# Attention units of an adaLN transformer layer: row maximum and exponential in halves of keys, normalisation and transposes of P later

## The chip, the cores and the metric

The kernel runs on all 8 cores of one Trainium2 chip. Each core computes one half (1024 rows) of one of the four sequences, and nothing is exchanged between cores. The metric is the device time of the slowest core in microseconds (us); less is better.

## What is computed

One layer: layer norm with a modulation by the conditioning vector, attention with 16 heads of 128 and rotary positions, an output projection with a gated residual, a second modulated norm, and a feed-forward with ternary weights and activations rounded to 8 bits. The change lies in the attention alone:

```python
h = _layernorm(x) * (1 + ca) + sa                     # x: 4 x 2048 x 2048
q, k, v = proj(wq), proj(wk), proj(wv)                # 16 heads of 128
q, k = apply_rope(q, k, sin, cos)
att = jnp.einsum('bhqd,bhkd->bhqk', q, k) * (1.0 / math.sqrt(HD))
att = jax.nn.softmax(att, axis=-1)
y = jnp.einsum('bhqk,bhkd->bhqd', att, v)
x = x + ga * (y.transpose(0, 2, 1, 3).reshape(b, t, c) @ wo.T)
h = _layernorm(x) * (1 + cb) + sb
h = silu(bitlinear(h, w1)) * bitlinear(h, w2)         # ternary weights, 8192 wide
x = x + gb * bitlinear(h, w3)
```

The scale of a ternary weight is the mean of the absolute values of the whole matrix, so w1 and w2 have to be read once in full before the feed-forward begins.

## The kernel before

The program is written by hand for each engine, with semaphores between them; every engine runs its list in order. The stages are: norm and transposition of the sequence with the projections of head 0 (to about 249 us), the attention (to about 1251 us), output projection, second norm and quantisation (to about 1397 us), the two first products of the feed-forward (to about 2303 us), and the third.

**Units.** The attention consists of 128 units (NU), 16 heads of 8 blocks of 128 queries. Unit u is block i = u % 8 of head h = u // 8. In a unit TensorE makes the scores of 128 queries against 2048 keys, four matmuls of 512 keys into PA, which is one buffer of four PSUM banks (`scores`, line 1262). VectorE finds the row maximum of all 2048 (line 715) and multiplies it by the scale (718); ScalarE computes the exponential in one instruction from PA into `pex`, one of two buffers, and the row sum with it (1052). VectorE inverts the sum (725) and multiplies P by it (728). TensorE transposes P in 16 pieces into PB (`transpose_p`, line 1273), VectorE copies them to `ptr` in two instructions (`copy_t`, 702). P·V is made for pairs of units (an item "AV", `weigh_values`, line 1224), ScalarE copies the result out, and SP stores it to DRAM.

**Order.** TensorE's list for unit u is scores(u), transposes of unit u-1, and two items (lines 1294 to 1299). scores(u) waits until the exponential of u-1 has read PA (1267). VectorE's list for u is maximum and bias of u, copies of the transposes of u-1, reciprocal and scaling of u (after the exponential of u), and the sums of weights (713 to 733).

**Items.** `unit_items(u)` (line 37) places the other work of TensorE by hand: in heads 0 to 11 the four K tiles and two Q tiles of the next head and four tiles of V of the next group of four heads; in heads 12 to 14 only K and Q; in head 15 none. "a" stands for a P·V, "m0" and "m1" for rows of the modulation (`mod_rows`, VectorE adds them up in `add_row`). Items take two PSUM banks in turn; ScalarE empties them (`evict`), and TensorE waits for that (`bank_wait`, 1201). GpSimd turns K and Q by their positions (`rotate`, 474), and scores of a head's first unit wait for all six of its tiles (1265).

**DMA.** Beside this 256 chunks of w1 and w2 (128 x 1024 fp32) go through a ring of four buffers; SP issues the load of chunk n+4 when chunk n is summed up (lines 332 to 336), two thirds of the sums are ScalarE's (1044), one third VectorE's (710), each at the end of its engine's list for a unit (`ABS_AT`). GpSimd issues the loads of K, Q and modulation weights into a ring of five (`load_piece`, 451; `PIECES_AT` puts each a unit behind the item that frees its buffer), of V's weights (`load_wv`) and, from unit 98, of the output projection's (`load_wo`). SP stores Y of pair p at its step u = 2p + 4 (337 to 342), behind the loads of that step.

## Time and profile before

| | |
|---|---|
| time, 3 runs | 2785.65, 2896.55 (median), 2980.31 us |
| profiled execution | 2783.56 us |
| its span, slowest core | 2782.0 us (core 7; the fastest core 2759.8) |
| TensorE busy in the span | 2463.0 us (89%) |
| VectorE busy | 1874.0 us (67%) |
| ScalarE busy | 1484.3 us (53%) |
| GpSimd busy | 812.3 us (29%) |
| granted clock, mean by core | 0.971 to 0.979 |

How to read it: the span goes from the first to the last instruction of the slowest core, and the time is that with what lies around it. Busy time is that of the engine's instructions and leaves out waits; matmuls overlap, so that a busy TensorE need not be at its peak. PE is TensorE, PEld its weight loads, DVE VectorE, ACT ScalarE, POOL GpSimd, SP the engine that only issues DMAs. The granted clock is a share of 2.4 GHz and has two levels, 0.5 and 1. An arrow names who ended an idle time or a wait.

### The profile page before, as it was taken

To read this page: it belongs to the slowest core of one execution; us is meant where nothing else is said; L and a number is where in the kernel's file an instruction comes from. 1 tells how busy PE (TensorE), PEld (TensorE's weight loads), DVE (VectorE), ACT (ScalarE), POOL (GpSimd) and SP (SyncE) were. 2 spreads that over 40 slices of the span, in tenths; PEclk is the share of its full clock that TensorE was granted. 3 is DMA by queue.
4 is the path that set the end of the run, shared out by engine and by line. 5 is a ranking of instruction groups with operands and counts; after the bars stand their busy time and mean duration, and the time that the engine had idled before them with its cause. 6 is when DMAs were issued, how large, how long until landed. Compare 5 with 4: busy or idle time off the path is not lost.

```text
span 2782.0 us, 41129 instructions; the slowest of 8 cores (2759.8 to 2782.0 us)
## 1 busy us (share of the span) xinstructions
PE 2463.0 (89%) x14000; PEld 1221.2 (44%) x14000; DVE 1874.0 (67%) x2236; ACT 1484.3 (53%) x1817; POOL 812.3 (29%) x685
## 2 busy tenths in 40 slices
PE   1189999999999988859799999999999988899998
PEld 1144555445555544434344444444444443344443
DVE  3574776777767776766857777777777769944343
ACT  0034555555555564425866666666666657832432
POOL 0034665555556656610012222222222220000000
PEclk9999999999999999889999999999999999999999
DMA  9964887978797789664457666767667665465663
GB/s 174 200 187 113 209 201 196 220 203 219 211 241 197 199 227 234 152 151 166 149 188 230 228 228 227 236 226 239 228 227 228 226 197 167 129 206 161 201 211 107
DMA packets 155949, 552.25 MB, mean 199 GB/s; under 512 B 17360, under 2 KB 25168, under 8 KB 150112
## 3 DMA queue, kind: packets, MB, share of 16 engines
q1 hardware_dynamic: 136160, 465.73, 50.7%
q0 software_dynamic: 19584, 83.89, 18.6%
q8 instruction: 115, 1.88, 0.3%
q14 instruction: 90, 0.74, 0.1%
HBM read 612.71 MB, written 20.74 MB: 228 GB/s over the span
## 4 chain that ended last, share of the span: by engine, by line
PE 62%; DVE 12%; DMA 11%; issue 6%; ACT 5%; another core or an unknown queue 2%; POOL 1%; SPq 0%; DVEq 0%; ACTq 0%; POOLq 0%
PE PA L1343 16%; PE PC L1219 8%; PE PC L1343 8%; PE PB L1343 8%; DMA absr<-w 7%; PE PC L1212 4%; PE PA L1404 4%; DVE nm L715 3%; PE PA L1269 3%; DVE qt L907 3%; PE PC L1404 2%; PE PB L1404 2%; PE PB L1279 2%; ACT pex L1052 2%; PE PC L1233 2%
## 5 line engine op out<-in xcount | busy, mean ns | idle before, releaser
L832 DVE TENSOR_SCALAR tern<-wld 128x1024 bf16<-128x1024 f32 x384 | 372.2, 993 | 393.8 <-ACT wld L1120 280.9
L1120 ACT ACTIVATE wld<-wld,cst,rws 128x1024 f32<-128x1024 f32 x384 | 463.5, 1232 | 215.4 <-DMA wld<-w 213.5
L1343 PE MATMUL PA<-q,tern 128*128 128x512 bf16 x2048 | 449.6, 380 | 6.4 <-DVE tern L836 4.8
L1052 ACT ACTIVATE pex<-PA,nm 128x2048 bf16<-128x2048 f32 x128 | 251.6, 1966 | 312.5 <-DVE nm L718 312.3
L1219 PE MATMUL PC<-h_sb,wrg 128*128 128x512 bf16 x1536 | 367.9, 395 | 44.5 <-ACT yst L1022 29.7
L531 POOL TENSOR_TENSOR sqacc<-sqacc,ubuf 128x1024 f32<-128x1024 f32 x64 | 194.9, 3046 | 697.7 <-ACT ubuf L1131 697.7
L715 DVE TENSOR_REDUCE nm<-PA 128x1 f32<-128x2048 f32 x128 | 292.6, 2286 | 72.1 <-PE PA L1269 71.4
L1343 PEld LDWEIGHTS PA<-q,tern 128*128 128x128 bf16 x2048 | 200.5, 98 | 250.0 <-issue 9.8
L1219 PEld LDWEIGHTS PC<-h_sb,wrg 128*128 128x128 bf16 x1536 | 151.4, 101 | 226.3 <-issue 79.1
L1212 PE MATMUL PC<-wvb,h_sb 128*128 128x512 bf16 x1024 | 232.4, 381 | 6.7 <-DMA wvb<-wv 6.2
L1044 ACT ACTIVATE absr<-absr 128x1024 f32<-128x1024 f32 x171 | 179.9, 1055 | 101.9 <-DMA absr<-w 101.8
L483 POOL TENSOR_TENSOR rt<-raw,sinT 32x512 f32<-32x512 f32 x96 | 118.0, 1229 | 384.7 <-ACT raw L1008 376.8
L1343 PE MATMUL PB<-q,tern 128*128 128x512 bf16 x1024 | 226.2, 379 | 0.0
L1343 PE MATMUL PC<-q,tern 128*128 128x512 bf16 x1024 | 226.2, 379 | 0.0
L1269 PE MATMUL PA<-ksb,qsb 128*128 128x512 bf16 x512 | 137.1, 392 | 55.5 <-ACT pex L1052 45.0
L1404 PE MATMUL PA<-tern,hff 128*128 128x512 bf16 x768 | 174.1, 379 | 2.7 <-DVE tern L836 1.8
L705 DVE COPY ptr<-PB 128x1024 bf16<-128x1024 bf16 x256 | 164.8, 685 | 2.4 <-PE PB L1279 1.5
L1279 PE MATMUL PB<-idb,pex 128*128 128x128 bf16 x2048 | 145.3, 228 | 20.1 <-DVE pex L728 19.6
L1279 PEld LDWEIGHTS PB<-idb,pex 128*128 128x128 bf16 x2048 | 130.0, 102 | 66.7 <-issue 56.0
L1155 ACT ACTIVATE ubuf<-ubuf 128x1024 f32<-128x1024 f32 x64 | 67.6, 1057 | 171.3 <-DVE ubuf L876 171.3
L1343 PEld LDWEIGHTS PB<-q,tern 128*128 128x128 bf16 x1024 | 100.4, 98 | 120.7
L1343 PEld LDWEIGHTS PC<-q,tern 128*128 128x128 bf16 x1024 | 100.4, 98 | 120.4
(205 smaller groups left out, 3392.4 us busy)
## 6 DMA issues: line engine op xcount, KB each, us to landing
wld<-w SPq DMA_DIRECT2D x512, 512.0 KB, 5.4
absr<-w SPq DMA_DIRECT2D x256, 512.0 KB, 8.1
wrg<-wmr POOLq DMA_DIRECT2D x64, 512.0 KB, 11.6
mring<-wmc POOLq DMA_DIRECT2D x8, 2048.0 KB, 49.6
xrg<-x SPq DMA_DIRECT2D x16, 1024.0 KB, 18.5
wrg<-wk POOLq DMA_DIRECT2D x16, 512.0 KB, 10.1
wrg<-wq POOLq DMA_DIRECT2D x16, 512.0 KB, 14.1
wvb<-wv POOLq DMA_DIRECT2D x16, 512.0 KB, 11.1
```

What stands on the lines that cost most here:

```text
L531: e.tensor_tensor(out=sqacc[:, :], in0=sqacc[:, :], in1=ubuf[:, :], op=ALU.add).then_inc(p_sq)
L715: e.tensor_reduce(out=nm[:, u % 4:u % 4 + 1], in_=PA[:, :], axis=AX.X, op=ALU.max, negate=True).then_inc(v_max)
L832: e.tensor_scalar(out=part(tn, hf, 1024), in0=weights(tau, hf), scalar1=MAGIC, scalar2=-1.0, op0=ALU.subtract, op1=ALU.max).then_inc(v_t)
L1044: e.activation(out=buf, in_=buf, func=AF.Abs, accum_out=accw[:, n:n + 1]).then_inc(a_abs)
L1052: e.activation(out=part(pex, u % 2, 2048), in_=PA[:, :], func=AF.Exp, bias=nm[:, 4 + u % 4:5 + u % 4], scale=SCALE_S, accum_out=lsum[:, u ...
L1120: e.activation(out=weights(tau, hf), in_=weights(tau, hf), func=AF.Identity, scale=rws[:, col:col + 1], bias=cst[:, 2:3]).then_inc(a_mg)
L1212: i = e.matmul(G[n % 2], h_sb[:, kc * T + t * 128:kc * T + (t + 1) * 128], part(wvb, kc, 512), start=(kc == 0), stop=(kc == NKC - 1))
L1219: i = e.matmul(G[n % 2], part(part(wrg, pc % 5, 2048), kc, 128), h_sb[:, kc * T + t * 512:kc * T + (t + 1) * 512], start=(kc == 0), stop=( ...
L1269: ins = e.matmul(part(PA, kb, 512), part(part(qsb, h % 2, OWN), i, 128), part(part(ksb, h % 2, T), kb, 512), start=True, stop=True)
L1279: i = e.matmul(part(TB[hf], j, 128), part(part(pex, u % 2, 2048), 8 * hf + j, 128), idb[:, :], is_transpose=True)
L1343: i = e.matmul(part(us[f % 2], th, 512), part(tn, kc, 128), q12[:, kc * OWN + th * 512:kc * OWN + (th + 1) * 512], start=(kc == 0), stop=( ...
L1404: i = e.matmul(ACC[tt], hff[:, k3 * OWN + tt * 128:k3 * OWN + (tt + 1) * 128], part(tn, k, 512), start=(k3 == 0), stop=(k3 == NFC - 1))
```

## The change

The row maximum and the exponential of a unit are made in two halves of 1024 keys. PA stays one buffer, but its halves are handed over singly: TensorE reports each half of the scores, the maximum of a half starts then, and the next unit's scores of a half start when that half's exponential is done. The bias comes from the lesser of the two (negated) half maxima, and the row sum from an addition of two half sums. VectorE normalises unit u-1 behind the maximum of unit u, and TensorE transposes the P of unit u-2 right behind the scores of unit u. P·V comes one unit later, projections and modulation rows are placed anew around it, and scores of a head wait at its first unit for K and the first Q tile only, at its fifth for the second. Two more P·V stand after the last unit instead of one.

```diff
--- before.py
+++ after.py
@@ -41,22 +41,22 @@
         g = h // 4 + 1
         p = [("K", h + 1, t) for t in range(4)] + [("Q", h + 1, t) for t in range(2)]
         p += [("V", g, 4 * (h % 4) + t) for t in range(4)]
-        place = {0: (0, 1), 1: (2, "a"), 2: (3, "m0"), 3: (4, "a"),
-                 4: (5, 6), 5: (7, "a"), 6: (8, "m1"), 7: (9, "a")}[i]
+        place = {0: (0, "a"), 1: (1, 2), 2: (3, "a"), 3: (4, "m0"),
+                 4: (5, "a"), 5: (6, 7), 6: (8, "a"), 7: (9, "m1")}[i]
     elif h < 15:
         p = [("K", h + 1, t) for t in range(4)] + [("Q", h + 1, t) for t in range(2)]
-        place = {0: (0, None), 1: (1, "a"), 2: (2, "m0"), 3: (None, "a"),
-                 4: (3, None), 5: (4, "a"), 6: (5, "m1"), 7: (None, "a")}[i]
+        place = {0: (0, "a"), 1: (1, None), 2: (2, "a"), 3: (3, "m0"),
+                 4: (4, "a"), 5: (5, None), 6: ("m1", "a"), 7: (None, None)}[i]
     else:
         p = []
-        place = {0: (None, None), 1: (None, "a"), 2: ("m0", None), 3: (None, "a"),
-                 4: (None, None), 5: (None, "a"), 6: ("m1", None), 7: (None, "a")}[i]
+        place = {0: (None, "a"), 1: ("m0", None), 2: (None, "a"), 3: (None, None),
+                 4: (None, "a"), 5: ("m1", None), 6: (None, "a"), 7: (None, None)}[i]
     out = []
     for w in place:
-        if w is None or (w == "a" and u < 3):
+        if w is None or (w == "a" and u < 4):
             out.append(None)
         elif w == "a":
-            out.append(("AV", (u - 3) // 2, 0))
+            out.append(("AV", (u - 4) // 2, 0))
         elif w == "m0" or w == "m1":
             out.append(("M", 2 * h + (w == "m1"), 0))
         else:
@@ -72,7 +72,7 @@
     ITEMS += [("V", 0, 4 * tg + t) for t in range(4)]
 for u in range(NU):
     ITEMS += [it for it in unit_items(u) if it]
-ITEMS.append(("AV", 63, 0))
+ITEMS += [("AV", 62, 0), ("AV", 63, 0)]
 INDEX = {it: n for n, it in enumerate(ITEMS)}
 FREED = []
 for n, it in enumerate(ITEMS):
@@ -710,27 +710,43 @@
             e.tensor_reduce(out=accw[:, n:n + 1], in_=part(absr, n % 4, 1024), axis=AX.X,
                             op=ALU.add, apply_absolute_value=True).then_inc(v_abs)
 
+        def row_max(u):
+            for hf in range(2):
+                e.wait_ge(pe_s, 2 * u + hf + 1)
+                c = 2 * (u % 2) + hf
+                e.tensor_reduce(out=nm[:, c:c + 1], in_=part(PA, hf, 1024), axis=AX.X, op=ALU.max,
+                                negate=True).then_inc(v_max)
+            e.wait_ge(v_max, 2 * u + 2)
+            c = 2 * (u % 2)
+            e.tensor_scalar(out=nm[:, 4 + u % 4:5 + u % 4], in0=nm[:, c:c + 1],
+                            scalar1=nm[:, c + 1:c + 2], scalar2=SCALE_S, op0=ALU.min,
+                            op1=ALU.mult).then_inc(v_bias)
+
+        def normalise(u):
+            c = 2 * (u % 2)
+            e.wait_ge(a_exp, 2 * u + 2)
+            e.tensor_tensor(out=lsum[:, 4 + u % 2:5 + u % 2], in0=lsum[:, c:c + 1],
+                            in1=lsum[:, c + 1:c + 2], op=ALU.add).then_inc(v_rec)
+            e.wait_ge(v_rec, 2 * u + 1)
+            e.reciprocal(out=lsum[:, 6 + u % 2:7 + u % 2],
+                         in_=lsum[:, 4 + u % 2:5 + u % 2]).then_inc(v_rec)
+            e.wait_ge(v_rec, 2 * u + 2)
+            e.tensor_scalar_mul(out=part(pex, u % 2, 2048), in0=part(pex, u % 2, 2048),
+                                scalar1=lsum[:, 6 + u % 2:7 + u % 2]).then_inc(v_norm)
+
         for u in range(NU):
-            e.wait_ge(pe_s, u + 1)
-            e.tensor_reduce(out=nm[:, u % 4:u % 4 + 1], in_=PA[:, :], axis=AX.X, op=ALU.max,
-                            negate=True).then_inc(v_max)
-            e.wait_ge(v_max, u + 1)
-            e.tensor_scalar_mul(out=nm[:, 4 + u % 4:5 + u % 4], in0=nm[:, u % 4:u % 4 + 1],
-                                scalar1=SCALE_S).then_inc(v_bias)
+            row_max(u)
+            if u >= 2:
+                copy_t(u - 2)
             if u:
-                unit_evict(unit_items(u - 1)[1])
-            if u:
-                copy_t(u - 1)
-            e.wait_ge(a_exp, u + 1)
-            e.reciprocal(out=lsum[:, 4 + u % 4:5 + u % 4],
-                         in_=lsum[:, u % 4:u % 4 + 1]).then_inc(v_rec)
-            e.wait_ge(v_rec, u + 1)
-            e.tensor_scalar_mul(out=part(pex, u % 2, 2048), in0=part(pex, u % 2, 2048),
-                                scalar1=lsum[:, 4 + u % 4:5 + u % 4]).then_inc(v_norm)
-            unit_evict(unit_items(u)[0])
+                normalise(u - 1)
+            for it in unit_items(u):
+                unit_evict(it)
             for n in ABS_AT[u]:
                 if ON_DVE[n]:
                     abs_sum(n)
+        copy_t(NU - 2)
+        normalise(NU - 1)
         copy_t(NU - 1)
 
         e.wait_ge(a_abs, NABS)
@@ -1049,14 +1065,17 @@
             e.wait_ge(v_bias, u + 1)
             if u >= 2:
                 e.wait_ge(pe_t, 2 * u - 2)
-            e.activation(out=part(pex, u % 2, 2048), in_=PA[:, :], func=AF.Exp,
-                         bias=nm[:, 4 + u % 4:5 + u % 4], scale=SCALE_S,
-                         accum_out=lsum[:, u % 4:u % 4 + 1]).then_inc(a_exp)
+            for hf in range(2):
+                c = 2 * (u % 2) + hf
+                e.activation(out=part(pex, 2 * (u % 2) + hf, 1024), in_=part(PA, hf, 1024),
+                             func=AF.Exp, bias=nm[:, 4 + u % 4:5 + u % 4], scale=SCALE_S,
+                             accum_out=lsum[:, c:c + 1]).then_inc(a_exp)
             evict(unit_items(u)[0])
             for n in ABS_AT[u]:
                 if not ON_DVE[n]:
                     abs_sum(n, part(absr, n % 4, 1024), abs_ld[n % 4], 16 * (n // 4 + 1))
         evict(unit_items(NU - 1)[1])
+        evict(("AV", 62, 0))
         evict(("AV", 63, 0))
 
         def stats2(tt):
@@ -1262,13 +1281,16 @@
         def scores(u):
             h, i = u // 8, u % 8
             if i == 0:
-                e.wait_ge(p_kq, 6 * (h + 1))
-            if u:
-                e.wait_ge(a_exp, u)
+                e.wait_ge(p_kq, 6 * h + 5 if h else 6)
+            elif i == 4:
+                e.wait_ge(p_kq, 6 * h + 6)
             for kb in range(4):
+                if u and kb % 2 == 0:
+                    e.wait_ge(a_exp, 2 * u - 1 + kb // 2)
                 ins = e.matmul(part(PA, kb, 512), part(part(qsb, h % 2, OWN), i, 128),
                                part(part(ksb, h % 2, T), kb, 512), start=True, stop=True)
-            ins.then_inc(pe_s)
+                if kb % 2:
+                    ins.then_inc(pe_s)
 
         def transpose_p(u):
             e.wait_ge(v_norm, u + 1)
@@ -1293,10 +1315,12 @@
                     ln_transpose(tg + 1, ((0, 1), (2, 3), (4, 5, 6, 7))[t - 1])
         for u in range(NU):
             scores(u)
-            if u:
-                transpose_p(u - 1)
+            if u >= 2:
+                transpose_p(u - 2)
             item(unit_items(u)[0])
             item(unit_items(u)[1])
+        transpose_p(NU - 2)
+        weigh_values(62)
         transpose_p(NU - 1)
         weigh_values(63)
 
@@ -1317,7 +1341,7 @@
         e.wait_ge(y_ld, 48)
         for b, cnt in enumerate(freed_for([("AV", p, 0) for p in range(60, 64)])):
             e.wait_ge(g_free[b], cnt)
-        e.wait_ge(a_exp, NU)
+        e.wait_ge(a_exp, 2 * NU)
         for tt in range(NTT):
             for c in range(4):
                 if tt == 0:
```

## Rows read from the trace of the kernel before

**Rows 1.** First line of the page.

```profile
span 2782.0 us, 41129 instructions; the slowest of 8 cores (2759.8 to 2782.0 us)
```

**Rows 2.** Stages: length, busy PE, PEld, DVE, ACT, POOL (instructions), clock, DMA share, GB/s.

```profile
249.00:1005.00 756.00, 705.16 (x4768) 384.40 (x4767) 550.99 (x675) 422.61 (x645) 451.69 (x446) 0.98 0.82 210
1005.00:1131.00 126.00, 98.31 (x677) 55.38 (x676) 90.15 (x113) 67.51 (x102) 76.32 (x77) 0.92 0.94 235
1131.00:1190.00 59.00, 49.72 (x340) 28.24 (x339) 41.65 (x53) 25.65 (x37) 38.15 (x40) 0.88 0.56 124
1190.00:1251.00 61.00, 35.16 (x269) 23.71 (x267) 42.08 (x58) 17.85 (x21) 3.73 (x8) 0.78 0.68 145
```

**Rows 3.** The same columns: head 10 units 1 to 3; unit 4 to head 11's first.

```profile
895.00:916.00 21.00, 20.77 (x156) 11.98 (x155) 16.69 (x21) 12.68 (x20) 19.43 (x18) 1.00 0.43 142
916.00:956.00 40.00, 37.30 (x253) 20.19 (x251) 28.71 (x36) 22.99 (x36) 16.84 (x19) 1.00 0.94 241
```

**Rows 4.** Timeline of PE, scores in head 10: start us, us, engine, line, what.

```profile
894.56 1.03 PE L1269 MATMUL PA<-ksb,qsb 128*128 128x512 bf16 x4
...
901.51 1.03 PE L1269 MATMUL PA<-ksb,qsb 128*128 128x512 bf16 x4
...
907.55 1.02 PE L1269 MATMUL PA<-ksb,qsb 128*128 128x512 bf16 x4
...
914.87 1.03 PE L1269 MATMUL PA<-ksb,qsb 128*128 128x512 bf16 x4
...
923.54 1.03 PE L1269 MATMUL PA<-ksb,qsb 128*128 128x512 bf16 x4
```

**Rows 5.** Waits, 249 to 1005 us: us in total, times, longest us.

```profile
ACT absr L1044 <- DMA absr<-w: 90.5, 32, 8.0
...
DVE accw L710 <- DMA absr<-w: 37.5, 13, 5.7
...
PE PC L1219 <- ACT yst L1022: 29.7, 11, 5.2
...
PE PB L1279 <- DVE pex L728: 11.8, 29, 2.4
```

**Rows 6.** Timeline of head 15, and the output projection's start; idle time in brackets.

```profile
1227.50 1.02 PE L1269 MATMUL PA<-ksb,qsb 128*128 128x512 bf16 x4 [1.62 <-ACT pex L1052]
...
1231.14 1.29 DVE L705 COPY ptr<-PB 128x1024 bf16<-128x1024 bf16 x2
1231.34 1.97 ACT L1052 ACTIVATE pex<-PA,nm 128x2048 bf16<-128x2048 f32 x1 [3.70 <-DVE nm L718]
...
1233.50 0.16 DVE L725 RECIPROCAL lsum<-lsum 128x1 f32<-128x1 f32 x1 [1.07 <-ACT pex L1052]
...
1233.54 1.27 PE L1269 MATMUL PA<-ksb,qsb 128*128 128x512 bf16 x4 [3.20 <-ACT pex L1052]
1233.77 0.75 DVE L728 TENSOR_SCALAR pex<-pex,lsum 128x2048 bf16<-128x2048 bf16 x1
1234.43 0.68 DVE L675 TENSOR_TENSOR modacc<-PC,modacc 128x512 f32<-128x512 f32 x1
...
1238.10 2.28 DVE L715 TENSOR_REDUCE nm<-PA 128x1 f32<-128x2048 f32 x1
...
1251.44 7.07 PE L1328 MATMUL PA<-wo,ysb 128*128 128x512 bf16 x32 [0.83 <-ACT ysb L1022]
```

**Rows 7.** Groups by line and shape: busy us, mean ns of one, idle before.

```profile
L1044 ACT ACTIVATE absr<-absr 128x1024 f32<-128x1024 f32 x171 | 179.9, 1055 | 101.9 <-DMA absr<-w 101.8
...
L710 DVE TENSOR_REDUCE accw<-absr 128x1 f32<-128x1024 f32 x85 | 103.0, 1211 | 51.8 <-DMA absr<-w 51.7
```

**Rows 8.** Timeline of POOL: issues of loads in head 1, from unit 4.

```profile
343.03 0.59 POOL L460 DMA_DIRECT2D wrg<-wmr  x1
...
363.47 1.18 POOL L460 DMA_DIRECT2D wrg<-wmr  x2 [6.26 <-PE PC L1247]
```

**Rows 9.** Chain that ended last, in order of time: start us, us, what.

```profile
1429.95 13.81 PE PA L1343 x64
```

## The prediction

> **What bounds the kernel now.** First the page: its span is 2782.0 us [rows 1]; with what lies around it the execution took 2783.56 us. The runs shown are 2785.65, 2896.55 (the median) and 2980.31 us; the profile stands beside the lowest, so the sum is made against 2783.56 and the answer is on that footing, not on the median's.
>
> Then the windows by stage [rows 2]. The change touches only the attention units: heads 0 to 11 (756 us), heads 12 and 13 (126), head 14 (59), head 15 with what follows it (61). TensorE is busy 705 of the 756 us of heads 0 to 11, so there it is nearly the bound; in head 15 it is busy 35 of 61 and is not.
>
> Then the timeline of TensorE in a quiet stretch of head 10 [rows 4]. From score to score, a unit with one projection and one P·V takes 901.51 - 894.56 = 6.95 us, a unit with a row of the modulation 907.55 - 901.51 = 6.04, the next one 914.87 - 907.55 = 7.32 (0.37 more than the same work took before), a unit with two projections 923.54 - 914.87 = 8.67. A head has four, two and two of them: 4 x 6.95 + 2 x 6.04 + 2 x 8.67 = 57.2 us, and twelve heads 687. They take 756: 69 us are lost.
>
> Where: the waits of this stretch [rows 5]. TensorE stands 29.7 us for a bank that ScalarE has not emptied and 11.8 for normalised P (line 728): 41.5. The granted clock is 0.98 [rows 2], about 15 us of the 756. Some 12 are left, 9 of them the 0.37 behind the 24 units with a row. The bank waits have a cause further back: ScalarE sits 90.5 us, VectorE 37.5, before the absolute sums of weight chunks that DMA has not brought [rows 5]. Inside a head the DMA engines are 0.43 busy in units 1 to 3 and 0.94 from unit 4 to the next head's unit 0 [rows 3]; there GpSimd's loads compete with the chunks.
>
> Last, the timeline of head 15, without projections and chunks [rows 6]. Score to score is 1233.54 - 1227.50 = 6.04 us: scores, maximum, bias, exponential, and the next scores wait for all of it. VectorE is idle 1.07 of it, before the reciprocal, so its own work is 6.04 - 1.07 = 4.97.
>
> **The change part by part.** *Two halves.* The maximum of 2.28 us [rows 6] becomes two of 1024 columns. Nearest row: 1211 ns for 1024 columns out of SBUF [rows 7]; half of 2.28 is the lower bound, so 0 to 0.14 more a unit; I take 0.14, for the fixed part of an instruction is paid twice. The exponential of 1.97 becomes two; the nearest row of its size is 1055 ns without a bias pointer [rows 7], so 2 x 1.055 - 1.97 = 0.14, plus a second accumulator read, for which I allow as much again: 0.14 to 0.28 a unit. ScalarE's idle time hides it: it is busy 423 of 756 us [rows 2]. Without that cover it would be up to 128 x 0.28 = 36 us. The small instruction that made the bias takes the lesser half in the same operation: nothing. The sum of the two row sums is new: one one-column instruction with its wait, as reciprocal start to scaling start, 1233.77 - 1233.50 = 0.27 us [rows 6]. VectorE's unit becomes 4.97 + 0.14 + 0.27 = 5.38.
>
> *The loop.* The first maximum starts when two of the four score matmuls are done; 64 matmuls of this size take 13.81 us [rows 9], so that is 0.43 earlier. The next scores start after the first half of the exponential: 1.97 - 1.05 = 0.92 earlier. 6.04 - 0.43 - 0.92 + 0.14 = 4.83 us, under VectorE's 5.38. So in head 15 VectorE sets the unit.
>
> *Normalisation behind the next maximum, transposes two units later.* VectorE no longer waits for the exponential (the 1.07), and TensorE's transposes find P normalised a unit ahead: the 11.8 goes to 0. Late next is VectorE itself: per head 8 x 5.38, six sums of 1.21, two row additions of 0.68 [rows 6], and 37.5 / 12 of waits for chunks are 43.0 + 7.3 + 1.4 + 3.1 = 54.8 us, still under 57.2, but only by 2.4. P·V comes one unit later, its buffers take that, and VectorE's copies still precede it by a unit.
>
> *Placement.* Every projection stays, some in other units; TensorE's sum per head is as before. The second Q tile gets until unit 4. GpSimd's loads move with the items that free their buffers: before, three from the start of unit 4 (343.03), one between, two in unit 6 (363.47) [rows 8]; after, one behind the fourth K tile, two behind the first row, one behind the second Q, and two only at the next head's start. Six in a row become four and two.
>
> *Heads 0 to 11.* Normalised P 11.8 to 0. Of the 12 that are left, 5 gained (0 to 12): the loop is 1.2 shorter. Bank waits 29.7: bounds are 29.7 gained, if the chunks come in time, and 10 lost, if a faster unit meets a fixed delivery; the gap in the loads and the shorter loop speak for the first, the busy DMA engines for the second; I take 14 gained. The clock loss of 15 follows stalls; I take 5 back. Gain 11.8 + 5 + 14 + 5 = 36 us.
>
> By the Trainium skill, "DMA: Bandwidth & Descriptors", section "Issuing engines are not separate DMA queues", transfers issued by SP and by GpSimd run on the same 16 engines and interleave. The trace agrees, with 0.94 busy in the loaded stretch against 0.43; by that rule alone the loaded stretches would not shorten at all, and the sum would be that of the first rival below.
>
> *Heads 12 and 13.* 126 us at 0.94 of the DMA engines [rows 2]: 118 us of transfers, which bounds the gain by 8; I take 4.
>
> *Head 14.* Each unit is the larger of TensorE's and VectorE's work. A projection is 16 matmuls, 13.81 / 4 = 3.45 us, so a unit with one and nothing else takes 8.67 - 3.45 = 5.22, and P·V 6.95 - 5.22 = 1.73. The units are 6.95, 5.38, 6.95, 6.04, 6.95, 5.38, 6.08, 5.38 = 49.1, plus 3 for its last late chunk: 52 against 59. Gain 7, between 4 and 10.
>
> *Head 15 and the end.* 7 x (6.04 - 5.38) = 5 gained. From the last maximum to the output projection are 1251.44 - 1238.10 = 13.3 us [rows 6]. Afterwards VectorE has one more pair of copies (1.29) and one more scaling (0.27 + 0.75) between the last maximum and the last scaling, and waits for transposes there (5.22 - 3.45 - 0.86 for four score matmuls = 0.9), where it waited 1.07 for the exponential [rows 6]: 1.29 + 1.02 + 0.9 - 1.07 = 2.1. I take 2 lost, 0 to 3.
>
> Sum: 36 + 4 + 7 + 5 - 2 = 50. 2783.6 - 50 = **2734 us**. Its own range is 2712 to 2756.
>
> **The rivals.** *Delivery sets the pace (0.25).* For it: 0.94. Against it: the loads now have a gap, and a quiet unit has room. Then only quiet units gain: 24 x 0.37 = 9, nothing in heads 12 and 13, 5 in head 14, 5 in head 15, less 2: 2783.6 - 17 = 2767 us.
>
> *All stalls go (0.18).* The shorter loop and the gap together carry TensorE over every late chunk: 756 falls to 687 + 5, 64 gained, with 8, 10, 5 and 1 lost: 2783.6 - 86 = 2698 us. Against it: 90.5 us of ScalarE's waits end by DMA, and ScalarE still empties the banks behind the same sum.
>
> *Slower: SP's queue (0.06).* The store of Y for pair p stands in SP's program at unit 2p + 4. P·V of that pair used to run a unit before; now it is the last item of that unit, and the next chunk loads are queued behind the waiting store. If a slot becomes free before that eviction, its load starts later by the P·V and its copy, at least 1.73 us; 60 stores, of which 40 / 61 fall in loaded stretches [rows 3], give 60 x 0.66 x 1.73 = 68 us, less the 17 above: 2783.6 + 51, and with the eviction itself (a few us over all) 2840 us. It decides where VectorE frees a slot while ScalarE is held by a late chunk; otherwise ScalarE copies Y before its own next sum, and the store waits for nothing that the loads would not wait for too. That is why it is small.
>
> *It does not do what it says (0.06).* The halves start no earlier because TensorE always still has projections before the next scores, and normalisation had been early enough: 705 of 756 busy speaks for it, head 15 and the 11.8 against. 2784, within 10.
>
> **How the numbers follow.** The forecast has 0.45. About 2% is what a measurement of this kernel can tell from no change: 2728 or less is faster, 2839 or more slower. Faster is the 0.18 and some 0.4 of the forecast's 0.45: 0.36. Slower is the 0.06 of SP's queue and a little for VectorE's thin 2.4 us: 0.07. Same is the rest, 0.57. The range from 2697 to 2778 leaves out half of the 0.18, most of the last rival and the slower one: 0.2.
>
> **What would show it.** Right: no wait of TensorE for line 728's successor; VectorE's wait for the exponential gone; score to score near 5.4 in head 15; a head of 57 to 60 us. DMA rival: ScalarE's waits for chunks as large as 90 us or larger, DMA over 0.9 in heads 0 to 11 as a whole. SP's queue: longer waits at the chunk sums in even units, chunk loads issued right behind the store. Wrong I am if VectorE has no idle time in heads 0 to 11, for then its 5.38 was too small, or if the maximum of half a row costs well over 1.21 us.

## The result and the profile after

The changed kernel takes 2767.6 us (median of eight executions), the kernel before 2788.5 beside it; the ratio is 0.9926, 95% interval 0.9910 to 0.9941. The gain is clear and it is 0.7%, some 20 us; 50 were forecast. Some executions of either kernel are disturbed and longer by some per cent; the ratio and the table below rest on undisturbed ones (their medians here are 2765.6 and 2785.7 us), and of e4, whose profiled execution is disturbed, the attention is read on the four cores where it is not.

The profiled execution took 2765.1 us. First the page of after: its span, and the groups that answer to [rows 1, 7].

```profile
span 2763.6 us, 42040 instructions; the slowest of 8 cores (2742.1 to 2763.6 us)
...
L1070 ACT ACTIVATE pex<-PA,nm 128x1024 bf16<-128x1024 f32 x256 | 282.9, 1111 | 325.0 <-DVE nm L721 321.8
...
L717 DVE TENSOR_REDUCE nm<-PA 128x1 f32<-128x1024 f32 x256 | 300.8, 1215 | 79.3 <-PE PA L1290 79.2
...
L1060 ACT ACTIVATE absr<-absr 128x1024 f32<-128x1024 f32 x171 | 180.1, 1058 | 61.8 <-DMA absr<-w 61.7
...
L710 DVE TENSOR_REDUCE accw<-absr 128x1 f32<-128x1024 f32 x85 | 102.9, 1211 | 107.7 <-DMA absr<-w 107.7
```

A half of the maximum costs 1215 ns (forecast 1.21 us). The idle time before sums of chunks fell on ScalarE from 101.8 to 61.7 us and doubled on VectorE, 51.7 to 107.7. The windows by stage of after's slowest core, as [rows 2] (heads 0 to 11; 12 and 13; 14; 15 with the end):

```profile
248.00:976.00 728.00, 691.87 (x4754) 381.92 (x4753) 579.16 (x864) 445.10 (x837) 443.49 (x446) 0.99 0.87 219
976.00:1117.00 141.00, 107.32 (x703) 58.74 (x701) 96.42 (x145) 70.62 (x132) 77.32 (x80) 0.85 0.87 208
1117.00:1175.00 58.00, 42.29 (x286) 23.17 (x286) 42.24 (x68) 26.81 (x49) 38.35 (x40) 0.87 0.45 105
1175.00:1230.00 55.00, 34.28 (x305) 23.48 (x305) 45.20 (x80) 20.49 (x40) 1.86 (x4) 0.92 0.86 180
```

So 756, 126, 59 and 61 us [rows 2] became 728, 141, 58 and 55: a gain of 28, a loss of 15, and gains of 1 and 6. What stands before and behind them grew by 1.6 us between the two slowest cores. The waits of heads 0 to 11, as [rows 5]:

```profile
POOL wrg L460 <- PE PC L1266: 96.6, 10, 10.9
...
DVE accw L710 <- DMA absr<-w: 63.6, 19, 6.5
...
PE PA L1290 <- ACT pex L1070: 27.7, 31, 3.0
...
ACT absr L1060 <- DMA absr<-w: 21.5, 14, 3.0
...
PE PB L1301 <- DVE pex L734: 3.7, 6, 1.0
```

Two more lines of the same view of before:

```profile
POOL wrg L460 <- PE PC L1247: 78.1, 12, 11.3
...
PE PA L1269 <- ACT pex L1052: 7.1, 4, 3.8
```

TensorE's wait for normalised P fell from 11.8 to 3.7 us. Its wait for a bank (29.7) is gone, and the wait of its scores for the exponential, 7.1 in before, stands there with 27.7. Behind it is VectorE, which waits 63.6 us instead of 37.5 for chunks, with the next maximum behind that wait. GpSimd waits in both kernels for the products of a modulation row (lines 1247 and 1266) before it may load. What follows when that wait ends is in the timeline of head 4's last unit and head 5's first (start us, us, engine):

```profile
546.90 1.06 POOL L460 DMA_DIRECT2D wrg<-wmr  x2 [10.89 <-PE PC L1266]
...
547.84 12.65 SPq L326 DMA_DIRECT2D absr<-w  x5
...
558.88 1.22 DVE L710 TENSOR_REDUCE accw<-absr 128x1 f32<-128x1024 f32 x1 [5.56 <-DMA absr<-w]
```

The second modulation row now stands in the last unit of a head. When it is done two buffers are free, GpSimd issues two loads at once, and the chunk that VectorE sums at the end of the next head's first unit, issued 0.9 us later, lands 10.9 us after its issue. Chunks issued in the last and the first unit of a head take 10.5 and 11.2 us, in units 2 and 3 (counted from 0) 4.6 and 4.9 (means over cores and heads). VectorE stands 5.56 us. The same, larger, at the end of head 12:

```profile
1028.92 0.60 POOL L460 DMA_DIRECT2D wrg<-wk  x1
1028.98 4.75 SPq L326 DMA_DIRECT2D absr<-w  x2
1029.51 0.55 POOL L470 DMA_DIRECT2D wo<-wo  x1
1030.03 1.09 POOL L460 DMA_DIRECT2D wrg<-wmr  x2
1031.07 0.57 POOL L470 DMA_DIRECT2D wo<-wo  x1
...
1045.79 1.22 DVE L710 TENSOR_REDUCE accw<-absr 128x1 f32<-128x1024 f32 x1 [11.91 <-DMA absr<-w]
```

Five loads in 2.7 us; the sum waits 11.91 us. Chunks issued in this unit take 18.8 us (mean over the cores).

### The profile page after: what moved, and what is told of

It is laid out like the page before. It is cut to its first block, busy times and chain, and to the rows that moved or that the text cites. A ratio compares the mean times of both kernels' runs of the same rounds, so it can differ in the third digit from the quotient of the medians.

```text
span 2763.6 us, 42040 instructions; the slowest of 8 cores (2742.1 to 2763.6 us)
## 1 busy us (share of the span) xinstructions
PE 2452.2 (89%) x14000; PEld 1217.3 (44%) x14000; DVE 1912.3 (69%) x2492; ACT 1509.1 (55%) x2073; POOL 802.5 (29%) x685
## 4 chain that ended last, share of the span: by engine, by line
PE 59%; DMA 14%; DVE 12%; issue 6%; ACT 5%; another core or an unknown queue 1%; POOL 1%; SPq 1%; DVEq 0%; ACTq 0%; POOLq 0%
PE PA L1367 16%; DMA absr<-w 8%; PE PC L1367 8%; PE PB L1367 8%; PE PC L1238 6%; PE PC L1231 5%; PE PA L1428 4%; DVE nm L717 3%; DVE qt L923 3%; PE PA L1290 2%; PE PC L1252 2%; PE PB L1301 2%; PE PC L1428 2%; PE PB L1428 2%; DMA mring<-wmc 2%
## 5 line engine op out<-in xcount | busy, mean ns | idle before, releaser
L1070 ACT ACTIVATE pex<-PA,nm 128x1024 bf16<-128x1024 f32 x256 | 282.9, 1111 | 325.0 <-DVE nm L721 321.8
L1238 PE MATMUL PC<-h_sb,wrg 128*128 128x512 bf16 x1536 | 352.6, 385 | 13.0 <-ACT h_sb L1010 7.8
L717 DVE TENSOR_REDUCE nm<-PA 128x1 f32<-128x1024 f32 x256 | 300.8, 1215 | 79.3 <-PE PA L1290 79.2
L1290 PE MATMUL PA<-ksb,qsb 128*128 128x512 bf16 x512 | 148.2, 398 | 91.0 <-ACT pex L1070 89.8
L1060 ACT ACTIVATE absr<-absr 128x1024 f32<-128x1024 f32 x171 | 180.1, 1058 | 61.8 <-DMA absr<-w 61.7
L710 DVE TENSOR_REDUCE accw<-absr 128x1 f32<-128x1024 f32 x85 | 102.9, 1211 | 107.7 <-DMA absr<-w 107.7
## 6 DMA issues: line engine op xcount, KB each, us to landing
wrg<-wk POOLq DMA_DIRECT2D x16, 512.0 KB, 11.1
wvb<-wv POOLq DMA_DIRECT2D x16, 512.0 KB, 11.1
```

What stands on the lines that cost most here:

```text
L717: e.tensor_reduce(out=nm[:, c:c + 1], in_=part(PA, hf, 1024), axis=AX.X, op=ALU.max, negate=True).then_inc(v_max)
L1060: e.activation(out=buf, in_=buf, func=AF.Abs, accum_out=accw[:, n:n + 1]).then_inc(a_abs)
L1070: e.activation(out=part(pex, 2 * (u % 2) + hf, 1024), in_=part(PA, hf, 1024), func=AF.Exp, bias=nm[:, 4 + u % 4:5 + u % 4], scale=SCALE_S, ...
L1238: i = e.matmul(G[n % 2], part(part(wrg, pc % 5, 2048), kc, 128), h_sb[:, kc * T + t * 512:kc * T + (t + 1) * 512], start=(kc == 0), stop=( ...
L1290: ins = e.matmul(part(PA, kb, 512), part(part(qsb, h % 2, OWN), i, 128), part(part(ksb, h % 2, T), kb, 512), start=True, stop=True)
```

## The experiments

Stage times are worked out on every core from the starts of the first maximum of heads 0, 12, 14 and 15 and of the last one, and are means over the cores (head 15: seven units). "Loads" is how many loads GpSimd issues in the last unit of a head, "V" and "S" how long VectorE and ScalarE wait for a chunk in a head's first unit, in us; all three are means over heads 0 to 11. The ratio is to the kernel before on the same chip; beside e1, e2, e3 and e6 there is one time of it alone, so there is none. The kernel before takes 2785.7 us beside after, 2786.8 beside e1, e2, e3 and e6, 2785.7 beside e4, e5 and e9, 2797.7 beside e7, e8, e10 and e11, and 2800.4 beside e12 to e15. So times of the last two groups can lie up to 15 us higher for the chip alone; within a group they compare as they stand.

| kernel | us | ratio | heads 0-11 | 12-13 | 14 | 15 | loads | V | S |
|---|---|---|---|---|---|---|---|---|---|
| before | 2785.7 | 1 | 747.8 | 125.6 | 57.1 | 48.3 | 0.33 | 0.8 | 4.8 |
| after | 2765.6 | 0.9926 | 725.6 | 137.4 | 57.0 | 39.8 | 2.33 | 4.1 | 0.7 |
| e1 | 2746.1 | | 725.8 | 121.4 | 55.6 | 40.4 | 2.33 | 4.1 | 1.0 |
| e2 | 2738.7 | | 712.6 | 118.3 | 61.1 | 40.0 | 0.33 | 1.7 | 1.9 |
| e3 | 2726.5 | | 713.6 | 112.8 | 56.7 | 40.2 | 0.33 | 1.8 | 2.1 |
| e6 | 2764.3 | | 724.5 | 135.4 | 59.5 | 39.9 | 2.33 | 4.1 | 0.9 |
| e4 | 2780.2 | 0.9972 | 726.7 | 137.8 | 60.2 | 46.4 | 2.33 | 4.6 | 0.7 |
| e5 | 2828.9 | 1.0171 | 777.0 | 135.1 | 63.0 | 49.2 | 2.33 | 1.1 | 0.0 |
| e9 | 2788.2 | 1.0011 | 750.2 | 125.6 | 57.4 | 48.5 | 0.67 | 0.6 | 4.4 |
| e10 | 2784.0 | 0.9953 | 742.4 | 118.4 | 66.9 | 48.1 | 1.17 | 2.0 | 2.0 |
| e11 | 2761.5 | 0.9866 | 736.1 | 116.8 | 59.6 | 40.5 | 2.17 | 4.9 | 2.9 |
| e7 | 2721.6 | 0.9734 | 702.0 | 114.9 | 57.5 | 40.1 | 2.33 | 2.4 | 0.0 |
| e8 | 2742.5 | 0.9805 | 711.6 | 116.2 | 56.1 | 48.2 | 0.33 | 0.3 | 1.8 |
| e12 | 2798.4 | 1.0003 | 750.8 | 116.9 | 69.3 | 47.6 | 0.50 | 1.0 | 4.4 |
| e13 | 2763.4 | 0.9883 | 717.3 | 139.0 | 56.6 | 39.8 | 0.50 | 0.7 | 0.9 |
| e14 | 2740.0 | 0.9790 | 710.4 | 113.7 | 58.3 | 46.6 | 0.33 | 2.4 | 2.3 |
| e15 | 2797.5 | 1.0003 | 754.0 | 122.5 | 61.0 | 40.8 | 2.33 | 6.3 | 2.7 |

**e1, e2, e3, e6: the loads, or SP's queue.** After, with the first eight loads of the output weight moved out of heads 12 and 13 (e1); with the loads of heads 0 to 13 in other units (e2); with both (e3); with SP's store of Y a step later (e6).

```diff
 e1, e3:
-            if 98 <= u < 114 and u % 2 == 0:
+            if 113 <= u < 117:
...
+                for c in (2 * u - 226, 2 * u - 225):
+                    load_wo(c // 4, c % 4)
 e2, e3:
+LATER = {"q": 3, "m0": 2, "m1": 1, "m2": 2, "k": 0, "m3": 0}
...
+    return first + (LATER[kind if kind in "kq" else "m%d" % (i % 4)] if 0 < first < 112 else 0)
 e6:
-            if u >= 4 and u % 2 == 0 and p < 60:
+            if u >= 5 and u % 2 == 1 and p < 60:
```

> The changed kernel, with the eight loads of the output projection's weights that GpSimd issues during heads 12 and 13 moved into units 113 to 116 (head 14), where its trace shows the DMA engines idle. Theory 'bunched loads': heads 12 and 13 took 137 us (core 7) instead of 125 because GpSimd issues five loads within 7 us at units 12.7 and 13.7 and the weight chunks behind them take over 20 us; without the eight, the two heads fall to 118 to 126 us and the whole to about 2750 (ratio 0.987). Rival 'SP's queue' (the store of Y now waits in front of the chunk loads): no change, 2765 (0.9925). Rival 'VectorE's list is too long': no change, 2765.

> The changed kernel, with GpSimd's loads of K, Q and modulation weights in heads 0 to 13 issued one to a unit (first row at the next head's unit 1, second at 2, third at 3, K at 5, fourth at 6, Q at 7) instead of in groups of two and three; the output projection's loads stay. Bytes, TensorE's order and all other lists are the same. Theory 'bunched loads': VectorE's and ScalarE's waits for chunks in heads 0 to 11 (64 and 21 to 25 us) fall by half or more, the heads by 15 to 25 us, heads 12 and 13 to 130 or less; the whole 2735 to 2745 (0.981 to 0.985). Rival 'total delivery' (DMA has too many bytes for a faster unit, whenever they are issued): within 5 us of 2765 (0.9925). SP's queue and VectorE's list: 2765.

> Both of the two edits before. Bunched loads: heads 12 and 13 near 115 us, the whole 2720 to 2735 (0.976 to 0.981). Total delivery: 2750. SP's queue, VectorE's list: 2765.

> The changed kernel, with SP's store of Y of pair p at its step 2p + 5 instead of 2p + 4 (and the load of the gate row one step later), so that the store no longer waits for a P·V of the same unit. Theory 'SP's queue': VectorE's 64 us of waits for chunks in heads 0 to 11 fall by 20 or more and the whole to 2740 or less (0.983). Bunched loads: within 3 us of the changed kernel, 2765 (0.9925).

e1 takes 16 us out of heads 12 and 13, e2 13 out of heads 0 to 11 and 19 out of 12 and 13, e3 12 and 25. No byte less is brought in the whole, but e1 and e3 bring seven loads of the output weight in head 14 that after brings in heads 12 and 13; e2 leaves those where they were. e6 changes no stage by more than 3 us: SP's queue is out. e2 and e3 did not do what their text said, one load to a unit: GpSimd has nothing to rotate in a head's last units and runs ahead, so K, Q and a row still go out close together, 2.2 loads in unit 6 (after 1.0). What they did take away are the two loads in unit 7.

**e4, e5, e9: which part gave the gain in heads 0 to 11.**

```diff
 e4:
-            for hf in range(2):
-                e.wait_ge(pe_s, 2 * u + hf + 1)
...
+            e.tensor_reduce(out=nm[:, u % 4:u % 4 + 1], in_=PA[:, :], axis=AX.X, op=ALU.max,
...
+            e.activation(out=part(pex, u % 2, 2048), in_=PA[:, :], func=AF.Exp,
 e5:
-            if u:
-                normalise(u - 1)
+            normalise(u)
 e9, to before:
+    late = kind == "q" or kind == "m" and i % 4 < 3
+    return first + (1 if late and 0 < first < 96 else 0)
```

> The kernel after with maximum and exponential whole again, as before; normalising behind the next maximum and P turned two units later stay. It asks which part of the change gave the 33 us in heads 0 to 11 (756.9 to 723.9 us on core 7). If the shorter loop of the halves gave them, heads 0 to 11 go back to about 750 us and head 15 from 40.3 to about 47 us, and the time is about 2767.6 + 26 + 7 = 2800 us. If normalising and turning later gave them, heads 0 to 11 stay within 5 us of 726 us (mean over the cores), only head 15 goes back, and the time is about 2775 us. Theory of the bunched loads: heads 12 and 13 stay at about 137 us in both cases, since the loads are issued in the same units as in after.

> The kernel after, but VectorE normalises P of a unit in that unit, behind its own exponential; the halves and the turn two units later stay. If normalising behind the next maximum was what the gain in heads 0 to 11 needed, VectorE waits there for the exponential again, at up to one half of 1.1 us in each unit that has no other evictions to cover it, and heads 0 to 11 grow by 10 to 30 us: 2778 to 2800 us. If the turn two units later alone takes away TensorE's wait for the normalised P (11.8 us before), heads 0 to 11 stay at 726 us within 5, and the time is 2768 us within 8. In head 15 the list of VectorE is not full, so it stays at 40 us within 3 in both cases.

> The kernel before, with the loads of the Q rows and of three of the four token rows of each head issued one unit later in heads 0 to 11, which is when after issues them. No computing moves. If the new times of the loads are part of the 33 us in heads 0 to 11, heads 0 to 11 fall from 748 us (mean over the cores) to 735 us or less and the time to about 2776 us. If the gain came from the computing (halves, normalising, turning), they stay at 748 us within 5 and the time at 2788 us within 6. Theory of the bunched loads: issued later and closer to the K row, they can cost too: up to 5 us for each head's first unit, as in after, 2788 + 12 x 5 / 2 = 2818 us at the most. Heads 12 and 13 are not touched: 125 us.

With whole instructions (e4) heads 0 to 11 keep the gain, 726.7 against 725.6 us; only head 15 goes back, by 6.6. With P normalised in its own unit (e5) they take 777, more than before. Two lines of e5 tell why, one from the groups by line and one from the waits of heads 0 to 11:

```profile
L728 DVE TENSOR_TENSOR lsum<-lsum 128x1 f32<-128x1 f32 x128 | 41.9, 327 | 181.6 <-ACT pex L1068 181.6
```

```profile
PE PA L1288 <- ACT pex L1068: 71.8, 98, 3.4
```

VectorE stands 181.6 / 128 = 1.42 us a unit for the second half of the exponential, against 1.07 in before [rows 6], and its list is longer by the sum of the row sums, 0.33. The next maximum comes late, and TensorE stands 71.8 us for the exponential behind it (27.7 in after). So the gain in these heads needs the later normalisation, and not the halves; what turning and placement give without it was not run. e9 gives before nothing, but it hardly did what it was made for: 0.67 loads go out in the last unit where after has 2.33. So what after's load times alone would do to before is not shown.

**e10, e11: loads kept apart by waits.** GpSimd waits before each load for the products of the unit ahead; the V weights come one to a unit, K, Q and the later rows are listed in units of their own, and the output weight's chunks come as in e1. The same edit in before and in after; the excerpt shows the wait alone.

```diff
+            if u and (PIECES_AT[u] or u % 32 < 4 and h < 12 or 113 <= u < 117):
+                done = [DONE[it] for it in unit_items(u - 1) if it]
+                if done:
+                    e.wait_ge(pe_g, max(done))
```

> The kernel before, in which GpSimd keeps its loads apart: each waits for the products of the unit ahead to be done, the V weights come one to a unit, the K row, the fourth token row and the Q row in units of their own, and the eight chunks of the output weight, one load in every second unit from 98 to 112 until now, two to a unit in units 113 to 116. No computing is changed. Theory of the bunched loads: before loses little to them (its K row already stands alone), so it gains some 10 us in heads 12 and 13 and up to 10 us in heads 0 to 11: 2788 - 15 = 2773 us. Theory that the total that is delivered sets the pace: no byte is taken away, so it stays at 2788 us within 8. Beside e11 it gives what the change is worth with the loads apart.

> The kernel after with the same loads as e10: apart, each behind the products of the unit ahead, the output weight's chunks in units 113 to 116. Theory of the bunched loads: heads 0 to 11 fall from 726 us (mean over the cores) to 705 to 715 us, heads 12 and 13 from 137 to 110 to 115 us, and the time to 2705 to 2725 us; against e10 that is 50 us, the whole of what the shorter loop was forecast to give. Theory that the total delivered sets the pace: heads 0 to 11 stay at 720 us or more, and the time is within 10 us of 2745 us, which the late output weight gave alone.

Here the expectation fell: e11's heads 0 to 11 take 736 us, more than after's 726 (the chip can account for part). The edit did not keep the loads apart either: with its waits GpSimd no longer runs ahead, and 1.84 loads go out in unit 6 and 2.17 in unit 7, where after has 1.0 and 2.33. So e11 points to the place, the last unit, and is no test of the distance. e10's head 14 lost 10 us, and e12's 12: there TensorE waits, 12.8 and 14.5 us at once, for a modulation row behind the output weight's chunks that I had moved. That is these kernels' own.

**e13, e15: two loads moved alone.** e13 is after with the two rows' loads one and two units later in heads 0 to 11; e15 is e3 with the same two loads back where after has them.

```diff
 e13, to after:
+LATER = {"q": 0, "m0": 0, "m1": 1, "m2": 2, "k": 0, "m3": 0}
 e15, to e3:
-LATER = {"q": 3, "m0": 2, "m1": 1, "m2": 2, "k": 0, "m3": 0}
+LATER = {"q": 3, "m0": 2, "m1": 0, "m2": 0, "k": 0, "m3": 0}
```

> The kernel after with one thing moved: in heads 0 to 11 the second and third token row of a head, which GpSimd issues in the last unit of the head ahead, are issued one and two units later in its list. If loads issued in a head's last unit are what makes the chunk of the next head's first unit late, VectorE's wait there falls from 4.1 us a head to 2 us or less, heads 0 to 11 fall from 726 to about 713 us (mean over the cores), and the time to about 2755 us. If the total delivered or another place sets it, they stay at 726 us within 5 and the time at 2768 us.

> The kernel e3 with only the second and third token row of each head back in the list where after has them, at a head's first unit, so that GpSimd issues them in the last unit of the head ahead. It is the counterpart of e13. If loads in a head's last unit are the cause, VectorE's wait in the first unit grows from 1.8 to about 4 us a head, heads 0 to 11 from 714 to 726 us or more, and the time to about 2740 us; heads 12 and 13 grow too, by a few us, since their rows move as well. Otherwise it stays at 2726 us within 6.

Waits of heads 0 to 11, of e13 and then of e15, each on its slowest core:

```profile
DVE accw L718 <- DMA absr<-w: 30.0, 13, 5.4
ACT absr L1068 <- DMA absr<-w: 28.2, 17, 4.0
...
PE PA L1298 <- ACT pex L1078: 18.6, 25, 2.5
```

```profile
DVE accw L719 <- DMA absr<-w: 86.1, 11, 10.1
...
PE PA L1299 <- ACT pex L1079: 53.3, 34, 6.8
ACT absr L1069 <- DMA absr<-w: 48.6, 22, 4.6
```

Both ways: VectorE's waits in a head's first unit fall from 4.1 to 0.7 us and rise from 1.8 to 6.3, heads 0 to 11 fall by 8 and rise by 40 us, and TensorE's wait for the exponential goes with them. Two loads of 512 KB a head, a unit or two earlier or later, can cost more than the whole change gave. The stall sits in the first unit of a head: it takes 10.3 us in after and 6.8 in e13, 8.0 in e3 and 12.5 in e15 (means over cores and heads). The fall was 4 us smaller than expected, on a chip on which before is 15 us slower; by the ratios, 0.9883 against 0.9926, the whole fell by 12 us, as expected. The rise was 28 us larger, and the chip does not explain it: e14, on the same chip as e15, takes 710.4 us in heads 0 to 11.

So the number of loads in the last unit is not the whole: after and e15 have the same 2.33 there, and e15 takes 28 us more. e15 issues another 2.6 in the unit ahead, after 1.0. With the loads of the last two units added up, e14 has 2.3, e2 and e3 2.6, after and e1 3.3, e11 4.0 and e15 4.95, and their heads 0 to 11 take 710, 713 and 714, 726, 736 and 754 us; e13, with 1.5 and 717, does not lie below. That order was seen afterwards, and no run was made to test it.

**e7, e8: a quarter of the chunks' bytes,** in after and in before.

```diff
+            w = 256 if n >= 4 else 1024
+            e.dma_start(out=part(absr, n % 4, 1024)[:, 0:w],
+                        in_=chunk(n)[:, 0:w]).then_inc(abs_ld[n % 4], 16)
```

> The kernel after, in which each chunk of the weights that is summed for the scales, from the fifth on, brings a quarter of its bytes (256 of 1024 columns); the sums still run over 1024 columns, so the weight scales, and with them the output, are those of other data. Work and waits stay; what SP's queue delivers falls to a quarter. If the deliveries hold the loop, VectorE's and ScalarE's waits for chunks (64 and 22 us in heads 0 to 11, 35 and 31 us in heads 12 and 13) go, heads 12 and 13 fall to 110 us or less and heads 0 to 11 to 705 us or less: 2720 us or less. If TensorE's or VectorE's own list held it, the stages stay within 5 us and the time is 2760 us or more.

> The kernel before with the same lightened chunks as e7 (a quarter of the bytes from the fifth on; the weight scales and the output are those of other data). If the deliveries hold before as well, it gains part of its waits for chunks (37.5 us on VectorE, 90.5 us on ScalarE in heads 0 to 11, which ScalarE largely has to spare): 2760 to 2775 us. If its computing holds it, it stays at 2785 us within 8. Either way e7 beside it shows the change without deliveries: a difference of 45 to 60 us if the loop's own gain was forecast rightly (50 us), about 20 us if it was not.

Heads 0 to 11 of e8, windows and waits:

```profile
257.00:970.00 713.00, 685.52 (x4684) 381.54 (x4778) 558.90 (x677) 421.38 (x645) 451.01 (x446) 1.00 0.53 108
```

```profile
ACT absr L1046 <- DMA absr<-w: 28.3, 11, 4.2
...
PE PB L1281 <- DVE pex L730: 16.3, 30, 2.4
...
PE PC L1221 <- ACT yst L1024: 2.3, 5, 1.0
```

and the waits of e7:

```profile
DVE accw L712 <- DMA absr<-w: 30.5, 11, 5.1
...
PE PA L1292 <- ACT pex L1072: 10.3, 13, 2.1
...
PE PB L1303 <- DVE pex L736: 7.4, 14, 1.0
```

In before, with no computing instruction of the loop touched, the bank waits fall from 29.7 [rows 5] to 2.3 us and the granted clock of these heads rises from 0.98 to 1.00: bank waits and lost clock were the deliveries' doing. What stays is the wait for normalised P, 16.3. Lighter chunks are not chunks on time everywhere: VectorE in e7 still waits 30.5 us for them. The change takes 9.6 us off heads 0 to 11 then (711.6 to 702.0), 1.3 off heads 12 and 13, 8.1 off head 15. The ratio of e7 to e8, 0.9734 / 0.9805 = 0.993, is after's to before.

**e12, e14: the change and the halves with e3's loads.** e12 is before with its loads listed in the units of e3's and the output weight's chunks as in e1 (not in the excerpt); e14 is e3 with e4's whole instructions.

```diff
 e12, to before:
+    if kind == "m":
+        return max(first, 8 * (i // 4) + (-2, 0, 1, 3)[i % 4])
+    return max(first, 8 * (i - 2) + (5 if kind == "k" else 7))
```

> The kernel before with its loads in the units in which e3 issues them: the second and third token row of a head at the start of that head and not in the last unit of the head ahead, the Q row and the next head's first row two to three units later, the output weight's chunks in units 113 to 116. No computing is changed. Theory that the change is worth what it is in the pairs so far (20 us as made, 20 us with light chunks, 25 us with paced loads): about 2745 to 2755 us beside e3's 2726. Theory of the prediction, that the loop's own gain is 50 us and only its loads were in the way: before gains no more than the output weight's 5 to 10 us, 2775 to 2785 us.

> The kernel e3 (after, loads spread, output weight's chunks late) with maximum and exponential whole, as in e4. If the halves are worth nothing where TensorE has products to do, only head 15 grows, from 40 to 47 us, with some 2 us in head 14: about 2735 us beside e3's 2726. If the shorter loop carries once the chunks come in time, heads 0 to 14 grow too, by 12 to 36 us: 2745 to 2770 us.

Waits of heads 0 to 11, e12 and then e3, each on its slowest core:

```profile
ACT absr L1056 <- DMA absr<-w: 79.2, 19, 9.0
...
DVE accw L722 <- DMA absr<-w: 43.5, 17, 5.9
...
PE PC L1231 <- ACT yst L1034: 31.3, 9, 6.2
...
PE PB L1291 <- DVE pex L740: 14.4, 31, 2.4
```

```profile
DVE accw L719 <- DMA absr<-w: 45.9, 15, 8.5
ACT absr L1069 <- DMA absr<-w: 34.6, 13, 4.9
...
PE PA L1299 <- ACT pex L1079: 20.6, 26, 3.5
...
PE PB L1310 <- DVE pex L743: 6.4, 11, 1.0
```

Before gains nothing in heads 0 to 11 from these loads: the waits are nearly those of [rows 5]. After gains 12, so there the pair differs by 750.8 - 713.6 = 37 us, where light chunks gave 10; e14, on e12's chip, differs by 40. My 20 us for the change, whatever the loads, fell. The loads do not go out alike, though: e12 issues 2.9 in unit 5, e3 2.25 in unit 6. How much of 37 is the loop's and how much is chunks that come in time only in after, the pairs don't separate. e14 beside e3: the halves are worth 6.4 us in head 15 and nothing that shows in heads 0 to 11 (710.4 against 713.6 us, on different chips).

e3 is the best kernel here: 2726.5 us, but from one execution, whose span is 2725.0. e14, nearly as good without the halves, has the interval: 0.9790, 0.9755 to 0.9826.

## Why the prediction was right and wrong

The time, 2767.6 us, lies in the range 2697 to 2778, not at the forecast 2734; the direction was right, the size was not. In means over the cores the sum 36 + 4 + 7 + 5 - 2 = 50 became 22 - 12 + 0 + 8.5 - 1.6 = 17. Against its own steps:

- **Head 15: right.** Forecast 5, measured 8.5 (48.3 to 39.8). The timeline of after's head 15, whose rows answer to [rows 6]:

```profile
1185.93 2.35 DVE L717 TENSOR_REDUCE nm<-PA 128x1 f32<-128x1024 f32 x2
...
1190.90 2.35 DVE L717 TENSOR_REDUCE nm<-PA 128x1 f32<-128x1024 f32 x2
...
1195.88 2.35 DVE L717 TENSOR_REDUCE nm<-PA 128x1 f32<-128x1024 f32 x2
```

  The unit is 4.97 us, not 5.38. VectorE does not wait in these units, so its list sets them, as forecast; but the list was taken too long. The two halves take 2.35 together where the sum had 2.28 + 0.14, the 4.97 from which the sum began held some 0.15 of waiting for scores (scaling of P ends at 1227.73 + 0.75, the next maximum starts at 1228.63), and the rest is instructions that overlap a little. e4 gives the part of the halves: without them head 15 takes 46.4 us, so 6.6 of the 8.5 are theirs.
- **The end: right,** 13.4 to 15.1 us, forecast 2.
- **Heads 0 to 11: mechanism half right, term too large.** Forecast 36; 22 in the mean, 28 between the slowest cores. Term by term, in means over the cores: the wait for normalised P falls from 12.8 to 4.6 us, 8 for the forecast 11.8. The time that the lower clock takes away (one less the granted share, summed over the stretch) falls from 11.1 to 5.8, which is the forecast 5; the windows have 0.98 and 0.99. The failing term is the 14 for bank waits. The bank wait goes, 23.7 to 0, but the wait of the scores for the exponential grows from 8.3 to 25.7: together 6 gained, and 2 of these are lost again to a new wait for K's weights. e8 shows that the stall was the late chunks' own; in after the late chunks stand on VectorE, in front of the maximum, and TensorE stands behind it. Some 5 us are left over, as many as were forecast for a shorter loop, but the loop did not give them: e4 and e14 lose nothing that shows here without the halves, and where the 5 come from no run tells. That VectorE no longer waits for the exponential is in after's groups by line, below, and with light chunks the change is worth 10 us here.

```profile
L728 DVE TENSOR_TENSOR lsum<-lsum 128x1 f32<-128x1 f32 x128 | 38.5, 301 | 0.0
```

- **Placement: the step that failed first.** "Six in a row become four and two" counted the loads and took the gap for good. The two that it put "only at the next head's start" go out in the last unit of the head ahead, as soon as the row is done (546.90 above). And it did not ask which chunk is in flight then: the one that VectorE needs next, with the maximum of the next unit behind it. e13 and e15 show it in both directions.
- **Heads 12 and 13: wrong in sign,** 12 us lost for 4 gained. "118 us of transfers, which bounds the gain by 8" is a bound from above only; from below there was none. The units in which the loads freed at a head's end meet those of the output weight grew: the last of both heads from 7.0 to 14.9 and 15.5 us, the first of head 13 from 11.6 to 15.1 (means over the cores). e1, which moves the output weight's loads away, brings the two heads to 121 us, e2, which moves the others and leaves those, to 118 (head 14 then takes 4 us more than in after), and e3 with both to 113.
- **Head 14: wrong,** 0 for 7. Its first unit takes 13.7 us where 6.95 and 3 for a late chunk stood; the other seven take 43.3 (mean over the cores), forecast 42.2. The miss is in the last chunks of head 13: those issued in its last unit take 18.4 us to land.
- **The rivals.** Delivery's 2767 is the measured time, by another way: it had 9 us in heads 0 to 11 and none in 12 and 13; there were 22 gained and 12 lost. That the number fits it is luck. By the prediction's own sign for it, 90 us or more of ScalarE's waits and DMA over 0.9, it is not seen either: 21.5 us and 0.87. That a total sets the pace is refuted by e3: the same bytes, 39 us less. SP's queue falls with e6. That all stalls go, 118 us in heads 12 and 13 and 692 in heads 0 to 11, was reached by e3 in the former, and nearly by e7, with light chunks, in the latter (702).

By the Trainium skill, "DMA: Bandwidth & Descriptors", section "Issuing engines are not separate DMA queues", loads of GpSimd and SP run on the same engines and interleave. The trace of after agrees: SP's chunks take 4.6 to 4.9 us in quiet units and 18.8 behind five loads of GpSimd. The conclusion I had drawn beside it, that loaded stretches cannot shorten, is what e2 disproves: with the same bytes heads 0 to 11 take 712.6 us, 35 less than in before, where the rival had 9 from the quiet units.

**Open.** Why before's chunks stay late with e3's loads: ScalarE waits 4.4 us in each head's first unit there (e12), with 0.5 loads in the unit ahead. Why e15 rises by more than three times what e3 had gained. Whether it is the last unit or the last two that count. No run moved the sums of chunks between the engines, or gave them a fifth buffer.

## What to carry to other kernels

When a change moves work that frees buffers, write down for each load that follows where it now goes out, which transfer is in flight then, and what stands behind the engine that waits for that one; a sum of bytes or a busy share of DMA tells none of this. A stall that ends on another engine's eviction may be a late transfer one step further back: lighten that transfer before you give the stall to the loop. The place of a load in its engine's list is not the time at which it goes out. And set a lower bound for every term: a bound on the gain says nothing of the loss.

## What was not expected of the hardware

A chunk of 512 KB takes 4.6 to 4.9 us from issue to landing in after's quiet units 2 and 3, and 18.8 us behind five loads of the same size that GpSimd issues within 2.7 us (end of head 12; means over the cores). A chunk of a quarter of that takes 2.3 us in the quiet unit 2, and still 7.7 in unit 7 behind two full loads (e7): there what goes ahead of the chunk costs more than its own bytes.
